# Two chained cross-attention layers on one core: matmuls with a matrix of ones in TensorE's waits, and a new table of order

## What was changed

`HEAT` names 20 TensorE steps and a number for each. Ahead of such a step, after its first bank is free and before the wait for operands, TensorE multiplies `onesb` by a broadcast view of itself, 512 columns in bf16, that many times (133 in all), into that bank. The step's first own matmul starts the bank afresh, so the products are never read. A step that takes several banks waits for the one that the plan expects free first, heats it, and then waits for the others. In `t` the wait for the bank now stands ahead of the wait for the operand. All numbers of the planner's tables are new as well.

```diff
-WIN = (-45.9, 19.0)
-HEADAT = -126
+WIN = (-44.6, 18.1)
+HEADAT = -102
 PREP = 15
-LATE = (-2.5, -10.5, 3.25, -7.75, 3.5, 16, 8.5, -4.75)
-STAY = dict(full=0.3, rows=0, grid=2, cols=2, rows32=0.3, cols32=0.3)
-PREFER = (0, 1)
+LATE = (-2.5, -6.75, -6.25, -12.75, 16, 10.75, 9, 3.25)
+STAY = dict(full=0, rows=0.6, grid=1, cols=1.5, rows32=1.5, cols32=3)
+PREFER = (0, 0.5)
-KEEP = 4
+KEEP = 16
-MARGIN = 1
+MARGIN = 2
 SHIFT = {
-    "E": 3, "E.0": 13, "E.1": 31.25, "E.2": -14.75, "E.3": -12.75, "E.4": -25.5, "E.5": -13.5, "E.6": -2.75,
...
+    "E": 11.5, "E.0": 13.25, "E.1": 30.25, "E.2": -14.75, "E.3": -15.5, "E.4": -12, "E.5": 3.5, "E.6": -7.75,
...
+HEAT = {
+    ("K", 0, 0): 17, ("s", 0, 0): 2, ("t", 0, 0, 0): 4, ("t", 0, 0, 1): 14, ("t", 0, 0, 2): 4,
+    ("o", 0, 0): 10, ("t", 0, 1, 1): 2, ("o", 0, 1): 3, ("O", 0): 8, ("O", 1): 2, ("q", 0, 0): 2,
+    ("S", 0): 2, ("t", 2, 0, 1): 1, ("S", 4): 2, ("S", 228): 2, ("q", 15, 0): 8, ("Z", 27): 7,
+    ("Z", 29): 17, ("Z", 31): 22, ("Y", 15): 4,
+}
...
+            def warm(use):
+                for _ in range(HEAT.get((name, *key), 0)):
+                    w.wait_ge(pool_init, 1)
+                    mm(bank[place[use]][:, :], onesb[:, :], onesb[:, :].unsqueeze(1).to_broadcast([128, 4, 128]), True, True)
+
             def take(*use):
                 if pl.before[use]:
                     w.wait_ge(*done(*pl.before[use]))
+                warm(use)
                 return bank[place[use]]
 
             def take_all(*uses):
+                if (name, *key) in HEAT:
+                    take(*min(uses, key=lambda use: pl.over[pl.before[use]] if pl.before[use] else 0))
                 for x in lasts([pl.before[use] for use in uses if pl.before[use]]):
                     w.wait_ge(*x)
                 return [bank[place[use]] for use in uses]
...
                 elif name == "t":
                     g, c, r = key
+                    pb = take("t", g, c, r)
                     w.wait_ge(*done("snp", g, c, r))
-                    pb = take("t", g, c, r)
```

## The program it belongs to

```python
# layer 0 (per batch row b): latents x, context ctx, 16 heads of 16
h  = concat([ctx, x]);  q = x @ q_w + q_b;  k, v = split(h @ kv_w + kv_b)
a  = softmax(where(mask, q k^T / 16, -inf));  o = (a v) @ out_w + out_b + x
x1 = gelu(rmsnorm(o, w) @ mlp_w1 + b1) @ mlp_w2 + b2 + x
# layer 1: 64 channels x 256 positions, 8 heads of 64
xn = groupnorm(x1);  q = Wq xn + bq;  k, v = split(Wkv ctx + bkv)
y  = softmax(q^T k / 8) v;  out = x1 + Wo y + bo
```

## The kernel as it stood

| | |
|---|---|
| median of 3 runs (lowest, highest) | 615.79 us (614.62, 616.93) |
| the profiled execution's own time | 617.08 us |
| its span in the trace | 615.3 us |
| mean granted clock of TensorE | 0.969 |
| busy: PE, DVE, ACT, POOL | 575.9, 558.1, 494.9, 419.0 us |
| chain that ended last | PE 69%, DVE 18%, POOL 5%, ACT 4%, DMA 3%, issue 2% |

### One profiled run, no edit

How to read it: one execution, slowest core, us unless ns; L and a number is a source line. 1 busy time by engine, 2 the same in 40 slices (tenths; PEclk the granted TensorE clock), 3 DMA queues, 4 the chain that set the end, 5 groups by cost and what they waited for, 6 DMA issues and landing times.

```text
span 615.3 us, 20844 instructions
## 1 busy us (share of the span) xinstructions
PE 575.9 (94%) x8436; PEld 466.8 (76%) x8436; DVE 558.1 (91%) x1099; ACT 494.9 (80%) x1863; POOL 419.0 (68%) x399
## 2 busy tenths in 40 slices
PE   5799989899999999999999999999999999998794
PEld 4689867787888787787878788787877787776663
DVE  5857888999999999999999999989899999999983
ACT  2747868998799778998799788997889887967860
POOL 2632476696668857697578757696767867776762
PEclk9859989999999999999999999999999999998988
DMA  8312110111111111121011111101010111010110
GB/s 268 85 37 63 58 53 2 36 34 30 28 37 54 36 44 29 34 65 36 22 43 54 45 37 29 29 26 45 19 44 20 36 46 45 19 35 16 41 28 10
DMA packets 50080, 26.44 MB, mean 43 GB/s; under 512 B 38048, under 2 KB 48320, under 8 KB 49984
## 3 DMA queue, kind: packets, MB, share of 16 engines
q1 hardware_dynamic: 49984, 25.11, 15.2%
HBM read 22.99 MB, written 2.10 MB: 41 GB/s over the span
## 4 chain that ended last, share of the span: by engine, by line
PE 69%; DVE 18%; POOL 5%; ACT 4%; DMA 3%; issue 2%; SPq 0%
PE bank L652 66%; DVE nm L1116 4%; POOL E1b L1348 3%; DVE E1b L1127 3%; PE bank L773 3%; DMA E1b<-in_w 2%; DVE nm L974 2%; DVE QS L1109 1%; ACT E1b L1279 1%; DVE E L984 1%; DVE PT L992 1%; POOL gs L1339 1%; POOL E L1308 1%; DVE ynT L1041 1%; ACT E L1200 1%
## 5 line engine op out<-in xcount | busy, mean ns | idle before, releaser
L1348 POOL TENSOR_TENSOR E1b<-E1b,rs 128x512 f32<-128x512 f32 x256 | 264.8, 1060 | 95.6 <-DVE rs L1122 95.2
L1279 ACT ACTIVATE E1b<-bank,nm 128x256 f32<-128x256 f32 x512 | 236.9, 497 | 33.4 <-DVE nm L1116 32.6
L1116 DVE TENSOR_REDUCE nm<-bank 128x2 f32<-128x512 f32 x256 | 164.4, 677 | 8.0 <-PE bank L652 7.4
L1127 DVE STREAM_TRANSPOSE E1b<-E1b 128x1024 f32<-128x1024 f32 x128 | 155.8, 1226 | 4.8 <-POOL E1b L1348 4.4
L652 PE MATMUL bank<-ctx,QS 64*128 64x256 f32 x1024 | 136.7, 399 | 4.4 <-DVE rr L1044 2.3
L652 PE MATMUL bank<-E1b,CT 32*64 32x256 f32 x4096 | 122.5, 386 | 12.9 <-issue 4.6
L652 PEld LDWEIGHTS bank<-E1b,CT 32*64 32x64 f32 x4096 | 94.3, 135 | 36.1 <-issue 8.7
L1279 ACT ACTIVATION_READ_ACCUMULATOR E1b<-bank,nm 128x1 f32 x512 | 116.8, 228 | 0.0
L652 PEld LDWEIGHTS bank<-ctx,QS 64*128 64x128 f32 x1024 | 93.9, 189 | 29.2 <-issue 4.9
L1200 ACT ACTIVATE E<-bank,nm 128x128 f32<-128x128 f32 x256 | 91.2, 410 | 8.6 <-DVE nm L974 8.5
L1200 ACT ACTIVATION_READ_ACCUMULATOR E<-bank,nm 128x1 f32 x256 | 63.8, 249 | 0.0
(11 more groups left out here) (112 smaller groups left out, 813.5 us busy)
## 6 DMA issues: line engine op xcount, KB each, us to landing
CT<-in_hT SPq DMA_DIRECT2D x256, 32.0 KB, 1.8
hraw<-in_hT SPq DMA_DIRECT2D x8, 512.0 KB, 3.5
ctx<-in_ctx SPq DMA_DIRECT2D x32, 128.0 KB, 2.7
xnat<-in_xn SPq DMA_DIRECT2D x8, 256.0 KB, 2.8
E1b<-in_w SPq DMA_DIRECT2D x2, 1024.0 KB, 9.7
out<-y SPq DMA_DIRECT2D x16, 128.0 KB, 1.7
E1b<-in_kvw SPq DMA_DIRECT2D x2, 256.0 KB, 4.7
mski<-in_msk SPq DMA_DIRECT2D x32, 1.0 KB
```

The costliest lines, as they stand in the source:

```text
L1116: e.tensor_reduce(nm1[:, u % 16, :], bank[place["S", u]][:, :].rearrange("p (i t) -> p i t", i=2), AX.X, ALU.max, negate=True).then_inc(dv ...
L1127: e.transpose(E1b[:, k:k + 2, :, :], E1b[:, k:k + 2, :, :]).then_inc(dve_steps, 1)
L1279: t = e.activation(E1b[:, r, i, :], bank[bk][:, i * 256:(i + 1) * 256], ACT.Exp, bias=nm1[:, r, i:i + 1], scale=1.0, accum_out=sum1[:, r, ...
L1348: e.tensor_tensor(E1b[:, u % 16, :, :], E1b[:, u % 16, :, :], rs1[:, u % 16, :].unsqueeze(2).to_broadcast([128, 2, 256]), ALU.mult).then_i ...
```

## Timing with the edit

Run time went down by 0.55%.

| | before | changed |
|---|---|---|
| median, measured side by side (lowest, highest) | 614.51 us (610.69, 616.93), 10 runs | 610.51 us (609.18, 612.07), 10 runs |
| the profiled execution's own time | 617.08 | 610.50 |
| its span | 615.3 | 608.7 |
| mean granted clock of TensorE | 0.969 | 1.000 |

The ratio is 0.9945, with a 95% interval of 0.9922 to 0.9969, which leaves out 1: 0.55% faster. The medians are 4.0 us apart, the two profiled executions 6.6.

The account below looks back on a forecast made before the run. The middle was taken as bound by TensorE, VectorE close behind, with 37.8 us at half clock elsewhere. Head 3.6, S 0.6 and tail 2.0 sum to 6.2 us: 615.79 to 609.6 us, range 603 to 614.5.

Parts of the forecast that it names:

- the ones hold the clock: Heating on TensorE keeps full speed; the rival denied it: 0.48 us a piece, some 630.1 us, chance 0.09.
- A heating piece, 0.24 us: Cost of one 512-column heating matmul on TensorE, read from the O step's row; ends 0.22 and 0.48 us.
- Head, 3.6 with ends 1.9 and 5.5: 0 to 48 us: first o at 31.3, O ending at 44.0 against 47.64 before, a gain of 3.6 us.
- O's eight pieces: Heating ahead of O in the head, where TensorE had no wait: counted in full as 1.92 us late.
- S, 0.6 with ends 0 and 1.3: S steps at 89 us: faster S gains at most VectorE's idle 1.25 us; taken 0.6 us.
- Tail, 2.0: From q 15 to the end: sum of -0.3, 1.7, -0.68 and 1.33, a gain of 2.0 us.
- The late pieces around q 15, S 228 and Z 27: Tail: 1.39 us to gain at q 15, less 1.01 and 0.70 us of lateness, together -0.3 us.
- VectorE's limit of 1.7 behind Z 29: Tail: Z 29 ends 2.1 us earlier, but VectorE's copies had 1.70 us idle ahead, so only 1.7 passes on.
- The lateness of Z 31, 0.68: Tail: 22 pieces ahead of Z 31 take 5.28 us in a wait of 4.60, late by 0.68 us.
- Late beginnings: Rival: pieces wait for a bank and begin late, worst case 616.6 us; chance 0.19 shared with hidden or given back.
- Hidden anyway, or given back: Rival: VectorE and GpSimd hold the head, the middle loses up to 3 us: 612.6 to 615.6; shared chance 0.19.
- Middle, 0 with 3 either way: 100 to 540 us: the new table's reordering counted at nothing, with 3 us either way.

Follow-up runs that it names:

- B: The changed kernel's new tables with no heating at all, against the kernel before: 614.94 us, ratio 1.0019.
- E: The changed kernel with VectorE's split w1l(2) moved from ahead of the first o's inputs to behind yy(0): 609.30 us, ratio to before 0.9923.
- F: C with all four VectorE w1l splits moved behind yy(0): 606.77 us, ratio to before 0.9881.
- A: The changed kernel's heating with all the old tables of the kernel before put back: 612.86 us, ratio to before 0.9978.
- G: The changed kernel with heating only ahead of Z 29, Z 31 and Y 15: 611.68 us, ratio to before 0.9944.
- C: The changed kernel without the 25 heating pieces ahead of O of group 0, S 228, q 15 and Z 27: 607.74 us, ratio to before 0.9894.
- H: C with 8 heating pieces ahead of Z 29 instead of 17 and 11 ahead of Z 31 instead of 22: 608.68 us, ratio to before 0.9908.

## Looking back

### Why the prediction was right, and which terms were off

The forecast, 609.6 us and faster, held (610.51), and so did its main mechanism: the ones hold the clock (B without them 0.50 from 23 to 45 us and 0.96 in the tail, the changed kernel 1.00 and 0.99), at a price well below what would have made it lose. The sum was 6.2, the profiles say 6.6 and the medians 4.0. That the sum comes so close to the profiles is luck: the head gave 2.4 us less than its term, S and tail 1.1 and 1.6 more. By its own steps:

- **A heating piece, 0.24 us:** too high. Ahead of Z 29 17 pieces take 3.78 us (578.58 to 582.36), 0.222 each; ahead of Z 31 0.220. The figure that the prediction set beside it from the Trainium skill, "TensorE: Matmul & The Clock Gate", section "Back-to-back issue gap", 0.216, is nearer. The trace agrees with it within 3%.
- **Head, 3.6 with ends 1.9 and 5.5: 1.2.** This is the term that failed, and at its first step: "Of what changes before 31 us I count only a loss of 0.4", so o at 31.3. It started at 33.27. Of these 2.0 us, 0.7 is the landing of w1, at 22.52 in this execution instead of 21.82. The rest, 1.3, is VectorE's: the cast of 0.4 was counted, and the split behind it, which in both kernels stands between the landing and o, was taken to be as long as before. It took 2.67 us instead of 1.30, 1.4 longer, beside GpSimd's products at 23.30 and 24.39. E and F show what the split costs at that place, 1.1 us, and B that the loss comes with the new order and not with the heating (10.85 us from the landing to o without it, 10.75 with it, 9.08 in the kernel before). From o to the K behind O the prediction was good: it gave 12.7 us, and it took 13.20 (16.74 before, 16.82 in B), of which 0.43 is the two pieces ahead of the last t that the prediction's sum forgot. O's eight pieces were counted at their full 1.92 us; taking them out gave 0.97 alone and 1.70 once VectorE was early too, since its six splits beside GpSimd's hlo (4.24 us for 2.46) held O back as well, which was not seen.
- The rule for this stands in the Trainium skill, "SBUF — State Buffer", section "Who interferes with whom": a VectorE instruction with two SBUF inputs contends with a GpSimd instruction that reads SBUF. The Trainium skill calls the port pair that they share an exclusive lock there. The split has two SBUF inputs. The one of 2.256 us, 1.78 longer than its neighbours, began at about 38.1, and GpSimd's instruction beside it ended at 40.06, 0.3 us before it; so the trace agrees, and with GpSimd idle all eight took 0.47 (F). The order rows shown ahead of the prediction had the split moved; GpSimd's side was not looked at.
- **S, 0.6 with ends 0 and 1.3: 1.7.** The step that failed is the bound: VectorE's idle time of 1.25 us ahead of one instruction was taken as all that a faster S could give. From the first S to the second row of 24 the stretch shrank by 2.17 us (12.55 to 10.38); 0.5 of the head's 1.17 was lost ahead of it, and with the new order, not the heating (from the K behind O to S it took 42.2 us in B and in the changed kernel, 41.7 in A and before). That the heating made S faster is not shown: B and G, with the new order and no heating there, took 10.51 and 10.52 us for this stretch. In any case one idle time of one engine bounds what that instruction gains, not what the stretch does.
- **Tail, 2.0: 3.6.** The late pieces around q 15, S 228 and Z 27 were counted at -0.3 and gave 0 (2.96 of lead on either side), and C shows the 1.56 us behind that balance. The 1.39 us to gain at q 15 was not the heating's: in the new order q 15 takes 2.00 us without it (B, C). VectorE's limit of 1.7 behind Z 29 was too tight again: the copy of the earlier trace rows came at 586.70, 1.92 us more ahead than Z 29, and Z 31 started 2.26 more ahead. The lateness of Z 31, 0.68, was not there: H and C give the same wait with 11 and 22 pieces. The prediction gave 1.02 for this stretch. Z 31's own 1.33 and Y 15's 0 came as counted (1.38 together).
- **The rivals:** the ones hold the clock at 0.222 a piece, below the 0.31 from which that rival decides. Late beginnings were not seen: ahead of Z 29 and Z 31 the first piece follows the step before it directly. "Hidden anyway, or given back" is what the head did (1.2, even below its 1.9) and the tail did not; in the middle nothing was given back.
- **Middle, 0 with 3 either way: 0.1**, and B bounds the whole new table by -0.3 and +2.6 us.

### What to carry to other kernels

Dummy matmuls pay where a wait of TensorE is long and known to stay, and each piece that outlasts its wait costs its full length, or shows up as soon as the other cause of that wait is removed; so take the pieces out place by place, and measure the places in pairs. A heating count belongs to a place in the order, not to a step's name: reorder and it must be counted again. When an edit moves a VectorE instruction with two SBUF operands, look at what GpSimd runs at its new place before pricing it from its old row, and at what stands behind it there (F's `ynT`).

### What the runs showed that was not expected

- A VectorE split of 0.47 us took 2.26 us beside a GpSimd product of 2.35 us, and 1.26 and 1.49 beside two shorter ones. Taking the two of 2.67 us together out of their place moved the first o by only 1.1 us.
- Without any heating ahead of the tail, and at half clock from 23 to 45 us, B and G ran the first S steps at full speed (2.86 us), which two executions of the kernel before ran at 5.49. And one program does not have one clock: executions of the kernel before ran at 0.967 to 0.986, with times 9 us apart.
- The landing of w1 moved from 20.46 to 22.94 us over thirteen profiles, and the head with it. It is larger than most of the edits tried there, so stretches counted from the landing tell the kernels apart and start times do not.
